# Attention kernel: scores from two f16 parts on four row groups, a third bank for the row maxima, other owners for small steps

## The chip, the cores and the metric

The program runs on one core of a Trainium2 chip. The metric is the device time of one execution in microseconds (us).

## The reference

Post-norm block on x of 8 batches x 512 tokens x 128 channels, all f32: attention with 16 heads of 8 channels and a learned periodic mask, residual and layer norm, then 8 experts of which each token takes two, residual and layer norm.

```
scores = jnp.einsum('bhqd,bhkd->bhqk', Q, K) / scale
mask = _tpms_mask(L, phase, threshold, temperature)
scores = scores + TPMS_WEIGHT * jnp.log(mask + 1e-06)[None]
attn = jax.nn.softmax(scores, axis=-1)
out = jnp.einsum('bhqk,bhkd->bhqd', attn, V)
...
x = _layernorm(x + attention(x))
x = _layernorm(x + experts(x))
```

## The kernel before, in words

Every engine has its own program, ordered by hand; semaphores join them. There are three stretches: a first stage (projections and the first maxima), the attention over 32 units, and the rest (output projection, norm, routing, experts), which the change leaves as it is but for the place of one bias.

**First stage.** For each batch b, `project` on TensorE makes q and k, and `project_v` makes v. ScalarE (`part0`, L689) rounds q and k plus bias to bf16, VectorE (`rest`, L1008) takes what is left, ScalarE (`part1`, L697) rounds that, and GpSimd (L856) subtracts once more: three bf16 parts. SyncE stores them to DRAM (`store_parts`) and loads for each unit six pairs of part of q and part of k, 48 rows (`load_part`, L260). VectorE also adds the v bias (`take_v`, L1000) and builds the mask's factors (L1035 to L1050). The masks of units 0 and 1 pass through ScalarE (`mask_exp`, `mask_ln`) and GpSimd (`clamp`, `split_mask`), and 32 row maxima are taken before the first unit starts.

**A unit** u is one head and four batches. For each of four key tiles kc, TensorE adds the mask into a score half (`add_mask`, L494: 4 matmuls on 64 columns of the array each, two at a time), adds the scores (`scores`, L503: 50 rows), and between these computes S for the maxima of unit u+2 (`s_chunk`, L421: 48 rows, written to one of the two halves of bank 2). A score matmul lies in one 64-row half of the array and the chunk behind it in the other. VectorE takes the negated row maximum of each chunk (`row_max`, L1017), 16 in a unit. TensorE turns the 16 columns of maxima into rows (`turn_max`, L426, into the half bank `misc`), VectorE splits them in two bf16 parts (`split_max`, L1025 and L1027), and SyncE writes them into rows 48 and 49 of q (`store_max`, L278), where the score matmul of the next unit subtracts them. ScalarE takes the exponential of each score half (L757), 8 of 1024 columns in a unit. `sums` (L486) multiplies the probabilities by v, two key tiles later, into the half bank `pv`; ScalarE copies it out (`copy_sums`, L764) and SyncE stores it. In two of the four key tiles `mask_arg` (L429) makes an argument for the mask of unit u+3 in `misc`, and ScalarE takes its exponential (L705); two logarithms (L713, L715) come in kc 0. GpSimd clamps and splits the mask (L862 to L876), SyncE moves it.

What sets the order around the change: each engine's hand-written list. TensorE runs in order: mask of half 0, scores and chunks of half 0, sums, mask argument, scores and chunks of half 1, mask of half 1. A chunk waits until the maximum two chunks back has been taken (L420). SyncE issues in a unit, in order: maxima, sums, mask factors, mask, q and k.

## Time and profile before

| | us |
|---|---|
| median of 3 runs (lowest to highest) | 843.65 (842.54 to 843.92) |
| the profiled execution | 846.59 |
| its span, first to last instruction | 844.8 |
| TensorE matmul busy in the span | 704.0 (83%) |
| VectorE busy | 546.5 (65%) |
| ScalarE busy | 530.1 (63%) |
| GpSimd busy | 488.0 (58%) |
| mean granted TensorE clock | 0.901 of full |

Busy time is the time that an engine works on at least one instruction; overlapping instructions count once. TensorE's ends are modelled, so neighbouring matmuls overlap in the list, and their starts say more than their lengths. The shares are averages over the three stretches, whose limits differ.

### The profile page before, as it was taken

How to read it: one execution, taken by the hardware profiler on the slowest of the kernel's cores; microseconds unless marked ns; L12 is line 12 of the kernel's file. 1: busy time of each engine (PE TensorE's matmuls, PEld its weight loads, DVE VectorE, ACT ScalarE, POOL GpSimd, SP SyncE). 2: the span in 40 equal slices, each digit the busy share in tenths (PEclk: the TensorE clock that was granted, in tenths of full speed). 3: DMA queues.
4: the chain of work that ended last, by engine and by line, in shares of the span. 5: the costliest groups of instructions: out<-in, count | busy, mean ns of one | idle time of the engine just before them, and what ended most of it. 6: DMA issues, size and time to landing. Idle time of an engine off the chain costs nothing.

```text
span 844.8 us, 17815 instructions
## 1 busy us (share of the span) xinstructions
PE 704.0 (83%) x5146; PEld 336.8 (40%) x5147; DVE 546.5 (65%) x1195; ACT 530.1 (63%) x701; POOL 488.0 (58%) x382
## 2 busy tenths in 40 slices
PE   5687998999999999999999985824699998999600
PEld 2321222222222222222222213713598888888600
DVE  5686876788878878888788506879234333443276
ACT  5523887888889888898888776712333433343315
POOL 4473564465575655756657707016677777777662
PEclk9756999999999999999999997855799999999955
DMA  5444664332323323233232212400111211113254
GB/s 200 155 165 151 188 202 120 89 76 75 78 70 85 79 75 80 66 86 82 72 79 73 52 33 87 125 7 0 41 52 51 53 50 53 50 53 50 44 174 125
DMA packets 56181, 72.70 MB, mean 86 GB/s; under 512 B 14004, under 2 KB 37044, under 8 KB 55764
## 3 DMA queue, kind: packets, MB, share of 16 engines
q1 hardware_dynamic: 50228, 60.48, 25.2%
q0 software_dynamic: 5056, 10.36, 4.8%
q10 hardware_dynamic: 864, 1.45, 0.5%
q8 instruction: 17, 0.28, 0.1%
q14 instruction: 16, 0.13, 0.1%
HBM read 36.77 MB, written 18.45 MB: 65 GB/s over the span
## 4 chain that ended last, share of the span: by engine, by line
PE 68%; DVE 11%; DMA 7%; SPq 5%; ACT 4%; POOL 3%; issue 3%; ACTq 0%; DVEq 0%; POOLq 0%
PE bank L503 14%; PE bank L494 14%; PE bank L486 13%; PE bank L640 12%; PE bank L653 7%; DMA arena<-m_parts 2%; DVE wgate L1262 2%; PE bank L429 2%; DVE arena L1191 2%; SPq L267 1%; SPq L288 1%; DMA v_all<-first_norm,arena 1%; SPq L269 1%; ACT arena L787 1%; PE bank L625 1%
## 5 line engine op out<-in xcount | busy, mean ns | idle before, releaser
L1019 DVE TENSOR_REDUCE neg_max<-bank 128x1 f32<-128x512 f32 x512 | 330.0, 686 | 86.5 <-PE bank L421 85.4
L757 ACT ACTIVATE arena<-bank 128x1024 f32<-128x1024 f32 x256 | 260.7, 1023 | 68.3 <-PE bank L494 56.2
L421 PE MATMUL bank<-arena 48*128 48x512 bf16 x512 | 168.6, 401 | 3.8 <-DVE neg_max L1019 3.1
L868 POOL TENSOR_TENSOR l_buf<-e_buf,l_buf 128x1024 f32<-128x1024 f32 x32 | 75.3, 2354 | 154.3 <-ACT e_buf L715 154.3
L503 PE MATMUL bank<-arena 50*128 50x512 bf16 x512 | 155.4, 384 | 0.0
L494 PE MATMUL bank<-mask,fold 128*64 128x512 f16 x1024 | 137.9, 388 | 8.8 <-DMA arena<-m_parts 8.0
L486 PE MATMUL bank<-arena,v_cur 128*9 128x512 f32 x1024 | 133.9, 595 | 0.1
L1231 DVE SCALAR_TENSOR_TENSOR mask<-bank,mask 128x512 f32<-128x512 f32 x78 | 53.9, 691 | 113.6 <-ACT mask L820 113.6
L640 PE MATMUL bank<-e_buf,arena 128*128 128x256 f16 x936 | 117.0, 276 | 9.8 <-DVE mask L1231 6.1
L640 PEld LDWEIGHTS bank<-e_buf,arena 128*128 x936 | 91.2, 99 | 24.1 <-issue 13.2
L820 ACT ACTIVATE mask<-bank 128x512 f32<-128x512 f32 x78 | 46.6, 597 | 86.0 <-PE bank L640 86.0
L943 POOL DMA_INDIRECT expert_rows<-l_buf,arena x78 | 77.1, 989 | 29.7 <-issue 21.0
L924 POOL DMA_INDIRECT v_all<-first_norm,arena x80 | 77.8, 973 | 27.8 <-issue 19.5
L653 PE MATMUL bank<-wdown,mask 128*128 x624 | 83.5, 277 | 0.8 <-DVE mask L1231 0.8
L494 PEld LDWEIGHTS bank<-mask,fold 128*64 128x64 f16 x1024 | 46.3, 109 | 85.3 <-issue 52.4
L503 PEld LDWEIGHTS bank<-arena 50*128 50x128 bf16 x512 | 28.5, 94 | 126.0 <-issue 66.6
L653 PEld LDWEIGHTS bank<-wdown,mask 128*128 128x128 f32 x624 | 76.7, 194 | 2.2 <-issue 1.3
L876 POOL TENSOR_TENSOR arena<-l_buf,arena 128x1024 f16<-128x1024 f32 x32 | 68.3, 2135 | 5.1 <-POOL arena L874 4.5
L421 PEld LDWEIGHTS bank<-arena 48*128 48x128 bf16 x512 | 40.9, 94 | 39.1 <-DVE neg_max L1019 17.1
L705 ACT ACTIVATE e_buf<-bank,bias 128x512 f32<-128x512 f32 x64 | 49.5, 773 | 10.9 <-PE bank L429 10.9
L713 ACT ACTIVATE l_buf<-e_buf,bias 128x1024 f32<-128x1024 f32 x32 | 36.5, 1139 | 8.0 <-POOL e_buf L862 8.0
L874 POOL CAST arena<-l_buf 128x1024 f16<-128x1024 f32 x32 | 33.2, 1036 | 8.6 <-POOL l_buf L870 8.0
(178 smaller groups left out, 717.5 us busy)
## 6 DMA issues: line engine op xcount, KB each, us to landing
mask<-arena SPq DMA_DIRECT2D x128, 128.0 KB, 2.3
arena<-qk_parts SPq DMA_DIRECT2D x60, 96.0 KB
wup<-expert_rows SPq DMA_DIRECT2D x16, 256.0 KB, 3.2
arena<-qk_parts SPq DMA_DIRECT2D x60, 64.0 KB
qk_parts<-arena SPq DMA_DIRECT2D x4, 768.0 KB, 4.3
qk_parts<-wup SPq DMA_DIRECT2D x4, 768.0 KB, 6.4
head_outputs<-o_sb SPq DMA_DIRECT2D x128, 18.0 KB
arena<-qk_parts SPq DMA_DIRECT2D x68, 32.0 KB
```

Of the source, the lines that this page charges most:

```text
L421: mm(sm[c % 2], qs[r][0:MROW, b * L + c * P:b * L + (c + 1) * P], ks[r][0:MROW, b * L:(b + 1) * L], start=True, stop=True).then_inc(S["sm_ ...
L486: last = mm(pv[32 * b:32 * b + HD + 1, :], v_cur[hpar][:, (q * QB + b) * KC + kc, :], probs[kc][:, b * L:(b + 1) * L], start=(kc == 0), st ...
L494: last = mm(st[half][64 * a:64 * a + 64, i * L:(i + 1) * L], fold[:], mk[r // 2][:, a, kc, :], start=first, stop=not first)
L503: last = mm(st[half][:, i * L:(i + 1) * L], ks[r][:, b * L + kc * P:b * L + (kc + 1) * P], qs[r][:, b * L:(b + 1) * L], start=first, stop= ...
L640: last = mm(banks[h][:, 512 * w + c * TW:512 * w + (c + 1) * TW], wpart[w][n][:, at:at + EW][:, bass.ds(e, P)], xT[r % 2][m], start=(k == ...
L653: last = mm(yp[:, 512 * n:512 * n + H], hh[h][:, c * TW + n * P:c * TW + (n + 1) * P], wdown[:, at:at + EW][:, bass.ds(e, P)], start=(2 * ...
L757: A(probs[kc][:, half * 1024:(half + 1) * 1024], st[half][:], ACT.Exp, scale=TPMS).then_inc(S["exp_done"], 1)
L868: nc.gpsimd.tensor_tensor(l_buf[:], e_buf[par][:], l_buf[:], ALU.subtract).then_inc(S["mask_sub"], 1)
L876: nc.gpsimd.tensor_tensor(lo_st[par], flat, hi_st[par], ALU.subtract).then_inc(S["mask_split"], 1)
L924: nc.gpsimd.indirect_dma_start(xs[r][n], None, x1_dram, bass.IndirectOffsetOnAxis(ap=gidx[r][:, n:n + 1].bitcast(U32), axis=0)).then_inc(s ...
L943: nc.gpsimd.indirect_dma_start(y_dram, bass.IndirectOffsetOnAxis(ap=sidx[r][:, n:n + 1].bitcast(U32), axis=0), yo[r][:, n * H:(n + 1) * H] ...
L1019: V.tensor_reduce(neg_max[:, r, c16:c16 + 1], sm[c16 % 2], AX.X, ALU.max, negate=True).then_inc(S["sm_done"], 1)
```

## The change

- q and k are kept as two f16 parts (`part0` and `rest`); `part1` and GpSimd's subtraction go. Three products remain (high x high, high x low, low x high): 24 rows, and 26 with the two rows of the maximum.
- A unit's four batches lie as two pairs, on two groups of 32 rows. The two score matmuls of a half and the two chunks behind them then address the four groups, and four different banks.
- The maxima's S rotates through three half banks (both halves of bank 2, and `misc`). `mask_arg` writes to one of these too.
- `turn_max` writes into the `pv` half bank, at the end of kc 1, after the sums of the unit before have been copied out; `sums` of kc 2 waits for the split maxima (`mt_used`).
- `copy_sums` moves from ScalarE to VectorE, between the maxima of kc 1; `split_max` follows the last maximum of kc 1.
- Units load four blocks (48 KB each) for q and k in place of six. The maxima are stored by four DMAs in place of two, and SyncE issues the sums' store ahead of them.
- First stage: three projection banks, v copied by ScalarE with its bias folded into the output bias (bv times Wo, one matmul), mask factors on GpSimd, mask factor DMAs on ScalarE's queue, v and mask arguments between the first chunks, eight part buffers in place of four.

```diff
-MROW = 6 * HD
+MROW = 3 * HD
+MS = 256.0
+S_BANK = (0, 1, 2, 0, 1, 2, 1, 2, 0, 1, 0, 1, 2, 0, 1, 2)
+S_BACK = (2, 2, 2, 2, 2, 2, 1, 1, 4, 2, 1, 1, 4, 2, 2, 2)
...
             def store_max(r):
                 for n in range(2):
-                    sp.dma_start(qs[r][MROW + n:MROW + n + 1, :], m_parts[:, r, n, :]
-                                 ).then_inc(s2["m_loaded"][r], 16)
+                    for p in range(2):
+                        sp.dma_start(qs[r][p][MROW + n:MROW + n + 1, :], m_parts[8 * p:8 * p + 8, r, n, :]
+                                     ).then_inc(s2["m_loaded"][r], 16)
...
+            def s_chunk(r, k, u, peeled):
+
+                first = peeled and u == 0
+                if k == 2 and first:
+                    pe.wait_ge(S["v_used"], 2)
+                if not first or k >= 3:
+                    pe.wait_ge(S["sm_done"], 16 * u + k - S_BACK[k])
+                p, b2, c = k % 2, k // 8, 2 * (k // 4 % 2) + k // 2 % 2
+                mm(smb[S_BANK[k]], qs[r][p][0:MROW, b2 * L + c * P:b2 * L + (c + 1) * P],
+                   ks[r][p][0:MROW, b2 * L:(b2 + 1) * L], start=True, stop=True).then_inc(S["sm_ready"], 1)
...
                 for i in range(2):
-                    b = 2 * half + i
-                    last = mm(st[half][:, i * L:(i + 1) * L], ks[r][:, b * L + kc * P:b * L + (kc + 1) * P],
-                              qs[r][:, b * L:(b + 1) * L], start=first, stop=not first)
-                    if i == 1 and not first:
-                        last.then_inc(S["st_ready"], 1)
-                    if not last_s:
-                        s_chunk(r2, kc, b, 16 * (u + 2) + 4 * kc + b)
+                    last = mm(st[half][:, i * L:(i + 1) * L], ks[r][i][:, half * L + kc * P:half * L + (kc + 1) * P],
+                              qs[r][i][:, half * L:(half + 1) * L], start=first, stop=not first)
+                if not first:
+                    last.then_inc(S["st_ready"], 1)
+                if last_s:
+                    return
+                if half == 0 and kc in (2, 3) and not (peeled and u + 3 >= NU):
+                    pe.wait_ge(S["val_used"], 6 + 2 * u + kc - 1)
+                for i in range(2):
+                    s_chunk(r2, 4 * kc + 2 * half + i, u + 2, peeled)
...
+                        if kc == 1 and not (peeled and u == NU - 1):
+                            if peeled and u == 0:
+                                pe.wait_ge(S["val_used"], 6)
+                            wait(pe, S["pv_evac"], u)
+                            turn_max((r + 1) % 4, u + 1)
...
                         for c in range(4):
+                            if kc == 1 and c == 2 and not (peeled and u == 0):
+                                copy_sums(u - 1, (r + 1) % 2, g, r)
                             if not (peeled and u >= NU - 2):
-                                row_max((r + 2) % 4, 4 * kc + c, 16 * (u + 2) + 4 * kc + c)
-                            if c == 1 and kc == 0 and not (peeled and u == NU - 1):
-                                split_max((r + 1) % 4, u + 1)
+                                row_max((r + 2) % 4, 4 * kc + c, u + 2)
+                        if kc == 1 and not (peeled and u == NU - 1):
+                            split_max((r + 1) % 4, u + 1)
```

How the instructions stand now, first on TensorE in kc 2 of a unit, before, from the first half's scores to the argument (bank0 and bank1 hold the score halves, bank2 the maxima's S, bank3 `pv` and `misc`):

```order
L503 MATMUL bank0<-arena 128x512
L421 MATMUL bank2<-arena 128x512 [waits sm_done]
L503 MATMUL bank0<-arena 128x512
L421 MATMUL bank2<-arena 128x512 [waits sm_done]
L486 MATMUL bank3<-arena,v_cur0 9x512 [waits exp_done,v_cur_ready]
L486 MATMUL bank3<-arena,v_cur0 9x512 x3
L429 MATMUL bank3<-fac1 128x512 [waits val_used]
```

The same engine and place in the changed program, from the end of kc 1 to the sums of kc 2:

```order
L439 MATMUL bank<-cpack,neg_max 16x128 [waits sm_done,pv_evac]
L509 MATMUL bank<-mask,fold 64x512 [waits exp_done,mask_loaded1]
L509 MATMUL bank<-mask,fold 64x512 x3
L518 MATMUL bank<-arena 128x512 x2
L433 MATMUL bank<-arena 128x512 [waits sm_done,val_used]
L433 MATMUL bank<-arena 128x512 [waits sm_done]
L501 MATMUL bank<-arena,v_cur 9x512 [waits mt_used,pv_evac,exp_done]
L501 MATMUL bank<-arena,v_cur 9x512 x3
```

The two scores (L518) now stand together ahead of the two chunks (L433); the turned maxima (L439) stand at the end of kc 1, wait for the copied sums, and the next sums (L501) wait for the split. On VectorE, kc 1 of a unit in the changed program (o_sb is the copied sum):

```order
L1063 TENSOR_REDUCE neg_max<-bank2 128x1 [waits sm_ready] x2
L1063 TENSOR_REDUCE neg_max<-bank3 128x1 [waits sm_ready]
L1070 COPY o_sb0<-bank3 128x512 [waits o_stored0,pv_step]
L1063 TENSOR_REDUCE neg_max<-bank2 128x1 [waits sm_ready]
L1063 TENSOR_REDUCE neg_max<-bank3 128x1 [waits sm_ready]
L1075 TENSOR_SCALAR m_parts<-bank3 16x128 [waits mt_ready]
L1077 SCALAR_TENSOR_TENSOR m_parts<-bank3,m_parts 16x128 [waits msub]
L1063 TENSOR_REDUCE neg_max<-bank2 128x1 [waits sm_ready] x4
```

Before, the split stood behind the second maximum of kc 0 and no copy was in this list. On SyncE's queue, one unit of the changed program:

```order
L304 DMA head_outputs<-o_sb 9x512 [waits pv_evac]
L304 DMA head_outputs<-o_sb 9x512 x3
L287 DMA arena<-m_parts 1x8x128 [waits mt_used]
L287 DMA arena<-m_parts 1x8x128 x3
L262 DMA fac<-mask_factors 15x8x64 [waits val_ready]
L262 DMA fac<-mask_factors 15x8x64
L297 DMA mask<-arena 64x1024 [waits mask_split,st_ready]
L297 DMA mask<-arena 64x1024 x3
L270 DMA arena<-qk_parts 24x1x1024 [waits st_ready]
L270 DMA arena<-qk_parts 24x1x1024 x3
```

Before, two DMAs of the maxima (L278) stood ahead of the sums' four (L295), and six loads closed the unit.

## Rows read from the trace of the kernel before

**Rows 1.** Busy time by stretch (windows): us, then PE, PEld, DVE, ACT, POOL, clock, DMA
```profile
300.00:313.13 13.13, 13.13 (x103) 3.57 (x100) 10.73 (x18) 11.62 (x14) 7.61 (x6) 1.00 0.30 75
...
121.00:134.10 13.10, 10.46 (x79) 2.75 (x79) 7.95 (x14) 8.20 (x11) 7.35 (x6) 1.00 0.57 184
...
470.00:500.00 30.00, 30.00 (x205) 7.15 (x205) 6.11 (x11) 21.62 (x23) 15.71 (x13) 1.00 0.17 43
```

**Rows 2.** Groups by line, 200 to 440 us: count, busy and mean, idle before and releaser
```profile
L1019 DVE TENSOR_REDUCE neg_max<-bank 128x1 f32<-128x512 f32 x293 | 188.8, 686 | 43.3 <-PE bank L421 43.3
L757 ACT ACTIVATE arena<-bank 128x1024 f32<-128x1024 f32 x147 | 149.4, 1023 | 27.6 <-PE bank L494 27.6
...
L486 PE MATMUL bank<-arena,v_cur 128*9 128x512 f32 x584 | 76.4, 595 | 0.0
```

**Rows 3.** Timeline of TensorE, 301.5 to 306.5 us: start, us, line, tile
```profile
301.26 0.39 PE L429 MATMUL bank<-fac 15*128 15x512 f16 x1
301.57 0.39 PE L503 MATMUL bank<-arena 50*128 50x512 bf16 x1
301.58 0.39 PE L421 MATMUL bank<-arena 48*128 48x512 bf16 x1
301.80 0.38 PE L503 MATMUL bank<-arena 50*128 50x512 bf16 x1
...
302.11 1.05 PE L494 MATMUL bank<-mask,fold 128*64 128x512 f16 x8
303.10 0.39 PE L503 MATMUL bank<-arena 50*128 50x512 bf16 x1
...
303.67 1.04 PE L486 MATMUL bank<-arena,v_cur 128*9 128x512 f32 x8
304.65 0.39 PE L503 MATMUL bank<-arena 50*128 50x512 bf16 x1
```

**Rows 4.** Timeline of VectorE around a split of the maxima
```profile
306.61 1.29 DVE L1019 TENSOR_REDUCE neg_max<-bank 128x1 f32<-128x512 f32 x2 [0.24 <-PE bank L421]
307.82 0.27 DVE L1025 CAST m_parts<-bank 16x128 bf16<-16x128 f32 x1
...
308.36 1.29 DVE L1019 TENSOR_REDUCE neg_max<-bank 128x1 f32<-128x512 f32 x2
```

**Rows 5.** Timeline of VectorE in the first stage: two additions of the v bias
```profile
25.25 1.27 DVE L1002 TENSOR_TENSOR v_all<-bank,rows 128x512 f32<-128x512 f32 x2
```

**Rows 6.** Timeline of ScalarE in a unit: the copy of the sums and what follows
```profile
311.99 0.59 ACT L768 COPY o_sb<-bank 128x512 f32<-128x512 f32 x1
312.52 1.02 ACT L757 ACTIVATE arena<-bank 128x1024 f32<-128x1024 f32 x1
```

**Rows 7.** SyncE's queue: last load of q and k, maxima's store; its time to landing
```profile
312.63 0.29 SPq L269 DMA_DIRECT2D arena<-qk_parts  x1
313.03 0.59 SPq L278 DMA_DIRECT2D arena<-m_parts  x1
...
DMA to landing us min/median/max: 2.2/2.7/4.1
```

**Rows 8.** Timeline of VectorE: splits of units 1, 8 and 30
```profile
76.66 0.27 DVE L1025 CAST m_parts<-bank 16x128 bf16<-16x128 f32 x1
...
176.05 0.27 DVE L1025 CAST m_parts<-bank 16x128 bf16<-16x128 f32 x1
...
465.49 0.27 DVE L1025 CAST m_parts<-bank 16x128 bf16<-16x128 f32 x1
```

**Rows 9.** Timeline of the first stage: the way of the first two masks
```profile
36.99 0.79 ACT L705 ACTIVATE e_buf<-bank,bias 128x512 f32<-128x512 f32 x1
...
39.95 4.22 POOL L856 TENSOR_TENSOR wup<-arena,wup 128x1024 bf16<-128x1024 f32 x2 [0.64 <-ACT wup L699]
...
44.26 1.04 POOL L862 TENSOR_SCALAR e_buf<-e_buf 128x1024 f32<-128x1024 f32 x1
...
62.90 2.12 POOL L876 TENSOR_TENSOR arena<-l_buf,arena 128x1024 f16<-128x1024 f32 x1
...
73.81 1.07 PE L494 MATMUL bank<-mask,fold 128*64 128x512 f16 x4 [4.56 <-DMA arena<-m_parts]
```

More of the change, by code:

```diff
@@ L165, in build @@
         wdown = sb("wdown", [P, NE * HID])
-        parts = [part.bitcast(BF16).rearrange("p (n s t) -> p n s t", n=3, s=2) for part in
-                 (arena[:, 5120:6656], arena[:, 6656:8192], wup[:, 0:1536], wup[:, 1536:3072])]
+        parts = [w[:, 1024 * i:1024 * (i + 1)].bitcast(F16).rearrange("p (k t) -> p k t", k=4)
+                 for w in (wup, wdown) for i in range(4)]
         z_all = tok_tiles(wgate[:])
@@ L334, in attend @@
                     lastg = peeled and g == NU // 4 - 1
+                    if not (peeled and u == 0):
+                        wait_alone(sp, S["sp_turn"], S["pv_evac"], u)
+                        store_o((r + 1) % 2, 2 * g + (r - 1) // 2, (r + 1) % 2)
                     if not (lastg and r == 3):
@@ L402, in project @@
             def project(b):
-                i = b % 2
                 pe.wait_ge(s2["x_loaded"][b], 16)
-                wait(pe, S["r1_ready"], b - 1)
+                wait(pe, S["r1_ready"], b - 2)
                 for s in range(2):
-                    last = mm(st[i][:, s * L:(s + 1) * L], wqkvo[:, s, :], xb[b], start=True, stop=True)
+                    last = mm(proj[b % 3][:, s * L:(s + 1) * L], wqkvo[:, s, :], xb[b], start=True, stop=True)
                 last.then_inc(S["proj_ready"], 1)
@@ L483, in sums @@
                     wait(pe, S["pv_evac"], u)
+                    if not last_turn:
+                        pe.wait_ge(S["mt_used"], u + 2)
                 hpar, q = par
@@ L525, in attend @@
                         add_mask(0, r, kc, True)
-                        scores(0, r, r2, kc, u, last_s, False)
-                        if kc == 0 and not (peeled and u == NU - 1):
-                            wait(pe, S["val_used"], 6 + 2 * u) if not (peeled and u > NU - 4) else None
-                            turn_max((r + 1) % 4, u + 1)
+                        scores(0, r, r2, kc, u, peeled, False)
                         if not (peeled and n < 2):
@@ L753, in attend @@
                         for half in range(2):
-                            if kc == 1 and half == 1 and not (peeled and u == 0):
-                                copy_sums(u - 1, (r + 1) % 2, g, r)
+                            if half == 1 and kc in (1, 2) and not (peeled and u + 3 >= NU):
+                                mask_exp(6 + 2 * u + kc - 1, u + 3, (r + 1) % 2, kc - 1, smb[2 * (kc - 1)])
                             act.wait_ge(S["st_ready"], 2 * n + half + 1)
@@ L760, in attend @@
                                 mask_ln(u + 2, r % 2, half)
-                        if kc in (1, 2) and not (peeled and u + 3 >= NU):
-                            mask_exp(6 + 2 * u + kc - 1, u + 3, (r + 1) % 2, kc - 1)
-            def copy_sums(u, par, g, r):
-                act.wait_ge(S["pv_step"], 4 * (u + 1))
-                wait(act, s2["o_stored"][par], 64 * (2 * g + (0 if r == 0 else (r - 1) // 2)) if r else 64 * (2 * g - 1))
-                nc.scalar.copy(o_sb[par][:], pv).then_inc(S["pv_evac"], 1)
             loop(act, 0, NU // 4, attend, True)
@@ L886, in _ @@
             pool.wait_ge(S["v_used"], B)
+            pool.wait_ge(S["v_ones"], 1)
             take_v(0, 0)
@@ L1008, in rest @@
             def rest(b):
-                i = b % 2
                 dve.wait_ge(S["part0_ready"], b + 1)
-                wait(dve, S["split_done"], b - 1)
                 for s, bcol in ((0, bqs[:]), (1, bqk[:, 1:2])):
-                    last = V.scalar_tensor_tensor(qkr[i][:, s, :], st[i][:, s * L:(s + 1) * L], bcol,
-                                                  parts[b % 4][:, 0, s, :], ALU.add, ALU.subtract)
+                    last = V.scalar_tensor_tensor(parts[b][:, 2 * s + 1, :], proj[b % 3][:, s * L:(s + 1) * L], bcol,
+                                                  parts[b][:, 2 * s, :], ALU.add, ALU.subtract)
@@ L1050, in _ @@
-            V.scalar_tensor_tensor(fac16[:, 1, 1], gq, SF, fac16[:, 1, 0], ALU.mult, ALU.subtract
-                                   ).then_inc(S["factors_ready"], 1)
-            take_v(0)
-            take_v(1)
-            rest(4)
-            take_v(2)
-            rest(5)
-            take_v(3)
-            rest(6)
-            rest(7)
-            for b in range(4, B):
-                take_v(b)
+                V.scalar_tensor_tensor(m_parts[:, r, 1, :], pv[0:16, 0:P], 1.0 / MS, m_parts[:, r, 0, :],
+                                       ALU.mult, ALU.subtract).then_inc(S["mt_used"], 1)
@@ L1063, in _ @@
+            rest(0)
+            rest(1)
+            dve.wait_ge(S["bvo_ready"], 1)
+            V.tensor_tensor(bob, bob, misc[:, 0:H], ALU.add).then_inc(S["bo_ready"], 1)
+            for b in range(2, B):
+                rest(b)
             dve.wait_ge(S["consts_loaded"], 16)
@@ L1066, in _ @@
             for k in range(16):
-                row_max(0, k, k)
+                row_max(0, k, 0)
             split_max(0, 0)
-            for k in range(16, 32):
-                row_max(1, k % 16, k)
+            for k in range(16):
+                row_max(1, k, 1)
             def attend(g):
```

316 lines of the change are left out of this document (161 added, 155 removed).

## The prediction

> **What bounds the kernel now.** I read the windows first, since the shares of the whole span mix three stretches. In a steady unit of 13.13 us TensorE shows 13.13 us of matmuls, VectorE 10.73, ScalarE 11.62 [rows 1]. The groups by line say the same from the other side: the maxima (L1019) and the exponentials (L757) stand idle only for TensorE, while the sums (L486) have no idle time ahead of them [rows 2]. The unit is thus bound by TensorE, and its price list comes from the starts in the timeline [rows 3]: eight mask matmuls 303.10 - 302.11 = 0.99 us, a sums step 304.65 - 303.67 = 0.98, a half's scores and chunks 302.11 - 301.57 = 0.54, a mask argument 301.57 - 301.26 = 0.31. A key tile is 0.99 + 0.98 + 0.54 + 0.57 = 3.08, four are 12.3, and two arguments (0.6) and the turned maxima (estimated 0.2) give 13.1, the whole unit.
>
> Inside the 0.54 a score and a chunk start 0.01 apart, and the next score 0.23 later [rows 3]. A pair therefore costs about 0.22, and 0.54 - 2 x 0.22 leaves 0.10 to 0.12 for going over to the next kind of matmul. The maxima cost VectorE (307.82 - 306.61) / 2 = 0.60 each when they stand back to back, and the split 308.36 - 307.82 = 0.54 [rows 4].
>
> **The packed matmuls (gain).** A half's two scores and two chunks now address four row groups. If all four run together, a half costs one 0.22 instead of two; eight halves save 8 x 0.22 = 1.76 us. The arguments gain nothing; the turned maxima, alone between two mask blocks, pay one more changeover (0.1). TensorE's floor for a unit is 13.13 - 1.76 + 0.1 = 11.5 us. The trace has no four at once. The lower bound of the gain is nothing (they run two by two, as the pairs do), the upper bound is 1.76; I take the upper one, because the nearest row, the pair on two row groups, shows both full overlap and no surcharge.
>
> The Trainium skill speaks against this in TensorE: Matmul & The Clock Gate, section Part 3: Packing small matmuls: four row tiles of 512 columns gave it 3.07 times one, not four. By that a half would cost 0.22 x 4 / 3.07 = 0.29, and an estimate of the unit is 0.5 us more than mine. The pair in this trace shows no such loss; no row has four.
>
> **The other floors.** VectorE gets the copy of the sums. Its price is not in the trace; the nearest row is the v addition from the same kind of bank, two in 1.27 us at 0.68 each, so one per 0.59 [rows 5], bounded below by ScalarE's 0.53 for the same copy, 312.52 - 311.99 [rows 6], above by 0.68. VectorE's floor is 16 x 0.60 + 0.54 + 0.6 = 10.8 us. ScalarE loses the 0.53: 11.62 - 0.53 = 11.1 at most. So three engines come to lie within 0.7 us, and what decides is how they wait for each other.
>
> **New waits in kc 1 and kc 2 (loss).** I walk the lists with these prices, 0 at the start of kc 1's mask. Scores and chunks 4, 5 start at 0.55, and VectorE starts on a chunk about 0.43 after its matmul started (0.39 for the matmul's own row [rows 3] and a little to pass the semaphore, an estimate). Their maxima end at 1.6 and 2.2. TensorE finishes the sums of the unit before at 1.75, the argument at 2.1; chunk 7 may not start before the maximum of chunk 5, so it stalls about 0.15. The copy runs 2.2 to 2.8, maxima 6 and 7 to 4.0, the split to 4.5. TensorE has turned the maxima at 3.3, does the mask and the scores of kc 2, and is at the sums at 4.35: there `mt_used` arrives at 4.6, a stall of 0.25. Behind the sums wait the argument, the other half's scores, and through them ScalarE's next exponential. The rest of the unit runs at TensorE's pace, since the third bank lets a chunk go with two maxima open. Unit: 11.5 + 0.4 = 11.9.
>
> **Maxima by four DMAs (risk).** Before, the split came in kc 0 and SyncE was the late one. Now the split ends 4.6 us after kc 1's start, and q rows are needed at the next unit's first mask, 9.2. SyncE's issue costs 0.59 for 16 pieces and 0.29 for an 8-row load [rows 7]; four stores of 8 pieces are between 1.2 and 2.4, the last one starts at 5.5 to 6.4, and lands 2.7 later at the median: 8.2 to 9.1, at the worst 4.1 later: 10.5 [rows 7]. It mostly fits, with nearly nothing left. I add 0.1. The sums' store ahead of it is ready at 2.8 and done before 4.6; q and k loads are fewer (four for six) and fall due a unit later, at no cost. The mask's way through GpSimd has 13.13 - 7.6 us to spare now [rows 1] and 4.4 then.
>
> **The attention's sum.** Unit 12.0 against 13.13: 1.13 saved. Between the splits of units 8 and 30 lie 22 steady units of 13.16; the seven before, 99.4 us, are 7.3 us over that pace [rows 8], while the expert weights and the residual input are being loaded. I count 28 units: 28 x 1.13 = 31.6. The last two, all TensorE in [rows 1] and without chunks, have only scores to pair: 8 x 0.22 less each, 3 us in sum. In the early units the maxima's store now has less room ahead of its deadline behind these loads; bounds are 0 and another 7.3; I add 3.
>
> **The first stage.** The first unit starts at 73.81, waiting for the maxima's DMA, which SyncE issues behind the masks [rows 9]. The masks' way: the second argument's exponential ends at 37.8, but GpSimd clamps only at 44.26, after the subtractions that end at 44.2; from there it is 20.8 us to the end of the second mask (65.0) and 8.8 to the first unit. Without the subtractions the clamp could go 6.4 us earlier; with factors built 5 us earlier, up to 14 if nothing else holds. Against it stand the factors' DMAs, now behind seven batches' roundings on ScalarE's queue, and the same bytes of parts to store (three blocks per batch, 6.3 MB in all by the code). I take 10, nearer to the row than to the hope. VectorE's 32 maxima (about 22 us) start when q and k of the first half have landed; with the v additions and the factors gone from its list they end before the masks do.
>
> **Sum.** -31.6 - 3 + 3 - 10 = -41.6. On the profiled execution's 846.59 this is 805.0; the runs' median stands 2.94 lower, and I predict that: 843.65 - 41.6 = 802.0 us.
>
> **Rivals.**
> 1. *No coupling.* The copy and the split find their gaps, and the unit is TensorE's 11.4 to 11.5: 28 x 0.5 = 14 less, 788. For it: slack of ScalarE and VectorE; against it: the walk above.
> 2. *Four matmuls cost more than one pair.* 0.29 for 0.22 at each half, the page's figure turned into this kernel's half: 8 x 0.07 = 0.5 a unit, 28 x 0.5 = 14 more, 816. Without the page the same case is bounded by 0.22 and 0.44 a half, and its first third gives the same.
> 3. *The first stage does not get shorter*, because the part stores (6.3 MB) or the factors' way hold the masks as before: 10 more, 812. For it: nothing of these bytes goes away; against: the clamp's clear wait in [rows 9].
> 4. *Slower: the four go two by two.* Scores 1 and 2 run as one pair, then the chunks as another. TensorE keeps its 13.13 + 0.1, while the waits of kc 1 and kc 2 stay: 13.13 + 0.1 + 0.4 = 13.65. 28 x 0.5 = 14 more than before, the last two units gain still, 3 + 3 cancel, first stage -10: 848. It decides from 0.40 us per half upward. For it: the two scores stand together and each chunk has a wait of its own ahead. Against: a chunk with such a wait starts 0.01 behind its score today [rows 3].
>
> The granted clock is no rival of weight: a window with only 10.46 of 13.10 us of matmuls still has 1.00, the upper level of 2.4 GHz [rows 1], and TensorE will be busier than that.
>
> **Chances.** Forecast (unit 11.8 to 12.3) 0.57; rival 1 0.13; rival 2 0.12; rival 3 0.12; rival 4 0.06. The range leaves out rival 4 and the far ends of the others, where the first stage gains nothing and the halves cost more as well: 783 to 824. A measurement of this kernel tells about 0.2% from no change, which is 1.7 us. Faster by more than that 0.93, within it 0.02, slower 0.05.
>
> **What would show it.** In the profile after: two scores and two chunks starting within 0.05 us, and the next block 0.34 later (right) or 0.55 (rival 4). A split of the maxima every 12.0 us. A wait of the sums for the split of 0.2 to 0.3 us a unit. First mask matmul of unit 0 at 60 to 66 us. I am wrong if the units are 12.6 or more with the four matmuls together: then a wait, most likely the maxima's store ahead of the mask, has taken TensorE's place.

## The result and the profile after

| | before | after |
|---|---|---|
| median (lowest to highest), us | 843.78 (842.54 to 845.15), 4 runs | 821.81 (821.40 to 823.32), 4 runs |
| span of the profiled execution, us | 844.8 | 819.8 |
| TensorE busy | 704.0 (83%) | 662.9 (81%) |
| VectorE busy | 546.5 (65%) | 550.8 (67%) |
| ScalarE busy | 530.1 (63%) | 510.5 (62%) |
| granted TensorE clock | 0.901 | 0.889 |

The ratio is 0.9734 (95% interval 0.9713 to 0.9755): 22.0 us less. I had predicted 802.0, that is 41.6 less, with a range of 783 to 824. The sign and the range hold; only 0.53 of the gain came. The two profiled spans differ by 25.0 us, 3 more than the medians, because the profiled execution of before (846.59) lay 2.8 above its median and that of the changed kernel 0.2 below. The accounts below are made between the two profiled spans.

The first mask matmul of unit 0 moved from 73.81 us [rows 9] to 61.25, so the first stage gave 12.6. From there to the last copy of the sums the attention took 429.1 us (to 502.96), now 416.0 (to 477.22): 13.2 less, where I expected 31.6. The rest took 341.8 and takes 342.6.

The splits of units 8 and 30 on VectorE's timeline of the changed kernel:

```profile
167.09 0.27 DVE L1075 TENSOR_SCALAR m_parts<-bank 16x128 f16<-16x128 f32 x1
...
448.34 0.27 DVE L1075 TENSOR_SCALAR m_parts<-bank 16x128 f16<-16x128 f32 x1
```

Between units 8 and 30 a unit takes (448.34 - 167.09) / 22 = 12.78 us. Before it was 13.16 from the same two units [rows 8], and I had forecast 12.0. The units are not alike: four in a row from the split at 309.08 take 11.92, 13.44, 12.43 and 13.31. The short one is the unit of my walk through the lists (11.9). Something comes on top of it in the others; over all 22 it is 0.86 us a unit. TensorE's timeline around the split at 309.08, and the start of a later unit:

```profile
300.23 0.39 PE L518 MATMUL bank<-arena 26*128 26x512 f16 x2
300.24 0.39 PE L433 MATMUL bank<-arena 24*128 24x512 f16 x2
300.55 0.62 PE L509 MATMUL bank<-mask,fold 128*64 128x512 f16 x4
302.44 0.62 PE L509 MATMUL bank<-mask,fold 128*64 128x512 f16 x4 [1.27 <-ACT arena L790]
...
306.92 0.39 PE L442 MATMUL bank<-fac 15*128 15x512 f16 x1
306.92 0.39 PE L518 MATMUL bank<-arena 26*128 26x512 f16 x2
307.14 0.66 PE L433 MATMUL bank<-arena 24*128 24x512 f16 x2
307.74 0.62 PE L509 MATMUL bank<-mask,fold 128*64 128x512 f16 x4
308.29 0.28 PE L439 MATMUL bank<-cpack,neg_max 128*16 128x128 f32 x1
308.50 0.62 PE L509 MATMUL bank<-mask,fold 128*64 128x512 f16 x4
309.05 0.39 PE L518 MATMUL bank<-arena 26*128 26x512 f16 x2
309.08 0.47 PE L433 MATMUL bank<-arena 24*128 24x512 f16 x2
309.81 1.05 PE L501 MATMUL bank<-arena,v_cur 128*9 128x512 f32 x8 [0.26 <-DVE m_parts L1077]
...
327.81 0.62 PE L509 MATMUL bank<-mask,fold 128*64 128x512 f16 x4 [1.33 <-DMA arena<-m_parts]
```

Three things are to be seen. Two scores and two chunks start within 0.01 us and the next block stands 0.32 later (300.23 to 300.55): the four run together. In kc 1 and at the start of kc 2 the blocks are longer, 307.14 to 307.74 and 309.05 to 309.81: the couplings through VectorE. And the first mask block of a unit, at 302.44 and at 327.81, stands behind a gap of 1.3 us. The second is laid to the maxima's DMA. The first is laid to an exponential, but SyncE had ended the issue of the maxima at 301.13, 1.31 ahead of it, and at 326.48, 1.33 ahead of the second: it is the same transfer. The waits of TensorE from 167 to 448 us, in total, times and longest, so have its share in the first two lines, 15.9 us or 0.72 a unit:

```profile
PE bank L509 <- ACT arena L790: 10.1, 8, 1.3
PE bank L509 <- DMA arena<-m_parts: 5.8, 7, 2.1
PE bank L501 <- DVE m_parts L1077: 4.5, 17, 0.3
```

SyncE's queue of the changed kernel, two units from one store of the sums to the next but one:

```profile
308.35 1.71 SPq L304 DMA_DIRECT2D head_outputs<-o_sb  x4
310.18 2.83 SPq L287 DMA_DIRECT2D arena<-m_parts  x4
313.39 0.91 SPq L262 DMA_DIRECT2D fac<-mask_factors  x2
315.00 2.47 SPq L297 DMA_DIRECT2D mask<-arena  x4
317.86 3.65 SPq L270 DMA_DIRECT2D arena<-qk_parts  x4
321.79 1.75 SPq L304 DMA_DIRECT2D head_outputs<-o_sb  x4
323.65 2.83 SPq L287 DMA_DIRECT2D arena<-m_parts  x4
327.02 2.45 SPq L297 DMA_DIRECT2D mask<-arena  x4
329.83 3.71 SPq L270 DMA_DIRECT2D arena<-qk_parts  x4
334.30 1.72 SPq L304 DMA_DIRECT2D head_outputs<-o_sb  x4
```

It has little room: 11.57 and 10.74 us of issuing in two units that last 25.95 us (86%), with gaps of a few tenths between the groups, two of 0.7 and 0.8. VectorE's timeline gives the other half:

```profile
319.21 0.68 DVE L1070 COPY o_sb<-bank 128x512 f32<-128x512 f32 x1
...
321.31 0.28 DVE L1077 SCALAR_TENSOR_TENSOR m_parts<-bank,m_parts 16x128 f16<-16x128 f32 x1
```

The sums were copied at 319.9, but their store began at 321.79, since the queue was at the loads until 321.5. The maxima were ready at 321.6, their first DMA was issued at 323.65, the last ended at 326.48, and the mask matmul waited until 327.81. The same stretch before, one unit of SyncE's queue:

```profile
300.12 1.23 SPq L278 DMA_DIRECT2D arena<-m_parts  x2
301.63 1.73 SPq L295 DMA_DIRECT2D head_outputs<-o_sb  x4
303.73 0.92 SPq L257 DMA_DIRECT2D fac<-mask_factors  x2
305.71 2.46 SPq L288 DMA_DIRECT2D mask<-arena  x4
```

With the six loads (3.57 us together) that is 9.9 us with the factors and 9.0 without, 9.5 in the mean of 13.16. The four larger loads cost as much as the six smaller ones, and the maxima went from 1.23 to 2.83. The queue thus rose from 9.5 to 11.15 us while the unit was to fall to 12.0. The sum alone would still fit into 12.0; it is the fixed order that makes the difference, since each group also waits for its data and pushes the groups behind it.

### The profile page after: what moved, and what is told of

It is laid out like the page before. It is cut to its first block, busy times and chain, and to the rows that moved or that the text cites. A ratio compares the mean times of both kernels' runs of the same rounds, so it can differ in the third digit from the quotient of the medians.

```text
span 819.8 us, 17841 instructions
## 1 busy us (share of the span) xinstructions
PE 662.9 (81%) x5148; PEld 324.6 (40%) x5149; DVE 550.8 (67%) x1204; ACT 510.5 (62%) x670; POOL 475.8 (58%) x391
## 4 chain that ended last, share of the span: by engine, by line
PE 48%; DVE 14%; POOL 9%; SPq 8%; issue 7%; ACT 7%; DMA 7%; ACTq 0%; POOLq 0%; DVEq 0%
PE bank L659 12%; PE bank L509 8%; PE bank L501 8%; PE bank L672 7%; PE bank L518 5%; DVE neg_max L1063 3%; POOL l_buf L917 3%; SPq L297 3%; SPq L270 3%; POOL arena L925 2%; DVE wgate L1287 2%; PE bank L409 2%; ACT arena L790 2%; DMA v_all<-first_norm,arena 2%; SPq L287 2%
## 5 line engine op out<-in xcount | busy, mean ns | idle before, releaser
L790 ACT ACTIVATE arena<-bank 128x1024 f32<-128x1024 f32 x256 | 254.3, 1027 | 59.9 <-PE bank L518 30.4
L509 PE MATMUL bank<-mask,fold 128*64 128x512 f16 x1024 | 148.4, 396 | 28.1 <-ACT arena L790 11.1
L501 PE MATMUL bank<-arena,v_cur 128*9 128x512 f32 x1024 | 136.3, 604 | 6.2 <-DVE m_parts L1077 5.1
L433 PE MATMUL bank<-arena 24*128 24x512 f16 x512 | 123.9, 404 | 2.5 <-DVE neg_max L1063 2.3
L518 PE MATMUL bank<-arena 26*128 26x512 f16 x512 | 107.7, 392 | 0.0
L659 PEld LDWEIGHTS bank<-e_buf,arena 128*128 x936 | 91.1, 99 | 24.4 <-issue 13.6
L509 PEld LDWEIGHTS bank<-mask,fold 128*64 128x64 f16 x1024 | 43.6, 110 | 91.1 <-issue 47.9
L518 PEld LDWEIGHTS bank<-arena 26*128 26x128 f16 x512 | 24.4, 91 | 114.3 <-issue 69.7
L911 POOL TENSOR_SCALAR e_buf<-e_buf 128x1024 f32<-128x1024 f32 x32 | 33.3, 1042 | 22.1 <-ACT e_buf L725 19.8
L433 PEld LDWEIGHTS bank<-arena 24*128 24x128 f16 x512 | 31.7, 92 | 26.4 <-DVE neg_max L1063 22.8
L832 ACT ACTIVATE e_buf<-bank 128x256 f16<-128x256 f32 x39 | 15.0, 384 | 36.5 <-PE bank L644 36.5
```

Source lines behind the costliest of these rows:

```text
L433: mm(smb[S_BANK[k]], qs[r][p][0:MROW, b2 * L + c * P:b2 * L + (c + 1) * P], ks[r][p][0:MROW, b2 * L:(b2 + 1) * L], start=True, stop=True). ...
L501: last = mm(pv[32 * b:32 * b + HD + 1, :], v_cur[hpar][:, (q * QB + b) * KC + kc, :], probs[kc][:, b * L:(b + 1) * L], start=(kc == 0), st ...
L509: last = mm(st[half][64 * a:64 * a + 64, i * L:(i + 1) * L], fold[:], mk[r // 2][:, a, kc, :], start=first, stop=not first)
L518: last = mm(st[half][:, i * L:(i + 1) * L], ks[r][i][:, half * L + kc * P:half * L + (kc + 1) * P], qs[r][i][:, half * L:(half + 1) * L], ...
L659: last = mm(banks[h][:, 512 * w + c * TW:512 * w + (c + 1) * TW], wpart[w][n][:, at:at + EW][:, bass.ds(e, P)], xT[r % 2][m], start=(k == ...
L790: A(probs[kc][:, half * 1024:(half + 1) * 1024], st[half][:], ACT.Exp, scale=TPMS).then_inc(S["exp_done"], 1)
```

## The experiments

Each ran beside the kernel before on its own chip, where before took 844.0 us (the first four experiments), 846.3 (the next four), 844.3 (the next two) and 843.9 (the last comparison). Medians are of two runs in the first eight, of four in the next two and of five in the last. "A unit" is the mean between the splits of units 8 and 30.

**The order of two stores.** The maxima are issued ahead of the sums:

```diff
+                    if not (lastg and r == 3):
+                        wait_alone(sp, S["sp_turn"], S["mt_used"], u + 2)
+                        store_max((r + 1) % 4)
                     if not (peeled and u == 0):
                         wait_alone(sp, S["sp_turn"], S["pv_evac"], u)
                         store_o((r + 1) % 2, 2 * g + (r - 1) // 2, (r + 1) % 2)
-                    if not (lastg and r == 3):
-                        wait_alone(sp, S["sp_turn"], S["mt_used"], u + 2)
-                        store_max((r + 1) % 4)
```

> The changed kernel with one difference: SyncE issues the four stores of the maxima ahead of the four stores of the sums (as the kernel before did), 1.8 us earlier where the queue runs late. Theory A (SyncE's issue time ahead of the maxima's store sets the unit, every second unit starts 1.3 us late for it): the splits come 12.0 to 12.3 us apart instead of 12.78, not less, since the queue's own issues with their gaps add up to about 12.2 a unit; 803 to 809 us. Theory B (the maxima land late because their transfer waits behind the bytes of q and k in the DMA engines, whatever the issue order): spacing stays above 12.6, 818 to 822 us.

Measured: 814.01 us (811.98 to 816.04), a unit 12.47. Its queue still issues without a pause to speak of:

```profile
301.00 3.62 SPq L270 DMA_DIRECT2D arena<-qk_parts  x4
304.75 2.79 SPq L287 DMA_DIRECT2D arena<-m_parts  x4
307.80 1.72 SPq L304 DMA_DIRECT2D head_outputs<-o_sb  x4
309.88 0.91 SPq L262 DMA_DIRECT2D fac<-mask_factors  x2
311.05 2.46 SPq L297 DMA_DIRECT2D mask<-arena  x4
```

Between my two expectations, so this run does not decide between them. Order alone gives 0.3 us a unit; the gaps between the queue's groups shrink to 0.1 to 0.4 us, and then its total is what remains.

**The loads out of the way.** The maxima and the sums first, then the loads of the unit before, a unit later; once with four stores of the maxima, once with two (the edit of the next experiment added).

```diff
+                    if not (peeled and u == 0) and not (lastg and r > 0):
+                        wait_alone(sp, S["sp_turn"], S["st_ready"], 8 * u)
+                        load_qk((r + 3) % 4, (2 * (g + 1) + (r - 1) // 2) if r else (2 * g + 1), (r + 1) % 2)
...
-                    if not lastg:
-                        wait_alone(sp, S["sp_turn"], S["st_ready"], 8 * (u + 1))
-                        load_qk(r, 2 * (g + 1) + r // 2, r % 2)
```

> As the run before, and the loads of q and k of unit u are issued one unit later, behind the maxima and the sums, where they still have a unit of room. Same number of issues. Theory A: the maxima now never wait in the queue, yet the queue's total is the same, so 12.0 to 12.2 a unit and 801 to 807 us. Theory B: no better than 818, as the bytes in the engines are the same.

> Two DMAs for the maxima, maxima first, q and k loads one unit later, together. Theory A: no wait for the maxima at the start of any steady unit, spacing 11.9 (the value of the undisturbed units of the changed kernel), 797 to 802 us. Theory B: above 815 us. Whatever is above 11.95 then belongs to another wait than SyncE's.

Measured: 1039.80 and 997.23 us. A miss, and a fault in my reasoning: TensorE's first block of a unit in the first of the two kernels waits for q and k themselves.

```profile
308.27 1.06 PE L509 MATMUL bank<-mask,fold 128*64 128x512 f16 x4 [6.99 <-DMA arena<-qk_parts]
```

The block that unit u leaves is loaded for unit u + 4, whose chunks read it in unit u + 2. So the loads have the time from the end of unit u to the start of unit u + 2, one unit, not two. Putting them later is no cure. Neither run says anything on the theories; they show how tight the loads' place is.

**Two stores for four.** For each of the two parts of the maxima, the two stores of 8 pieces become one DMA of 16 pieces, which goes to two rows 32 apart:

```diff
                 for n in range(2):
-                    for p in range(2):
-                        sp.dma_start(qs[r][p][MROW + n:MROW + n + 1, :], m_parts[8 * p:8 * p + 8, r, n, :]
-                                     ).then_inc(s2["m_loaded"][r], 16)
+                    dst = q_pair[r % 2][64 * (r // 2) + MROW + n:64 * (r // 2) + MROW + n + 33:32, :]
+                    sp.dma_start(dst, m_parts[:, r, n, :]).then_inc(s2["m_loaded"][r], 16)
```

> The changed kernel with the maxima stored by two DMAs of 16 pieces instead of four of 8 (both row groups by a partition step of 32); order as in the changed kernel. Theory A: 1.3 us less in the queue for each unit, so its total falls to about 10.9 and the unit to 11.9 to 12.1; 798 to 805 us. Theory B: nothing changes in what the engines carry, 817 to 822 us.

Measured: 793.04 us (791.25 to 794.83), ratio to before 0.9392; a unit 12.03. The unit is the one that theory A named, the time lies 5 us below its 798 to 805, and theory B, by which nothing would change, is out. Its queue:

```profile
300.39 1.76 SPq L303 DMA_DIRECT2D head_outputs<-o_sb  x4
302.27 1.22 SPq L287 DMA_DIRECT2D arena<-m_parts  x2
305.44 2.45 SPq L296 DMA_DIRECT2D mask<-arena  x4
308.25 3.71 SPq L270 DMA_DIRECT2D arena<-qk_parts  x4
312.73 1.71 SPq L303 DMA_DIRECT2D head_outputs<-o_sb  x4
```

The maxima cost 1.22 for 2.83, and behind them the queue has idle time again (303.49 to 305.44). The same bytes go to the same places; only the number of issues is halved. Nearly all of TensorE's wait for the maxima's DMA is gone; from 167 to 430 us the view of its waits has one line left:

```profile
PE bank L500 <- DVE m_parts L1076: 3.0, 12, 0.3
```

Against the profile of the changed kernel the last copy of the sums comes 28.7 us earlier, at 448.56: 16.7 are the 22 steady units, 8.3 the seven early ones, 3.7 the first unit's start (57.57 for 61.25). The last two I had not counted on, which is why the time fell below the expectation. Of the 3.7, 2.1 is not the edit's: GpSimd's first clamp stands at 31.76 for 33.89, ahead of anything that the edit touches. From the clamp to the first mask matmul it is 27.3 us in every kernel with four stores and 25.8 in this one, and this 1.5 is the edit's.

**Are the four matmuls worth it?** On top of this kernel, the two pairs of batches lie side by side on the same 26 rows, so that only two row groups are used; each score is followed by its chunk.

```diff
-                if not first:
-                    last.then_inc(S["st_ready"], 1)
...
+                    if i == 1 and not first:
+                        last.then_inc(S["st_ready"], 1)
+                    if not last_s:
...
+                        s_chunk(r2, 4 * kc + 2 * half + i, u + 2, peeled)
```

> The run with two maxima DMAs (793 us, units of 12.05) with one difference: a unit's two pairs of batches lie side by side on the same 26 rows, so that score, chunk, score, chunk address only two row groups, as in the kernel before. Data, DMAs and products are the same. Theory A (the four groups are what took TensorE's time down): a half's four matmuls take two slots of 0.22 again, 1.76 us a unit; TensorE's floor is 13.2 and the unit 13.2 to 13.6: 825 to 838 us. Rival C (the unit is now held by waits between the engines, and packing only fills the pauses): below 12.6 a unit, under 810 us.

Measured: 823.96 us (823.81 to 824.11), ratio to before 0.9743, a unit 13.03. Both lie just under theory A (825 to 838, 13.2 to 13.6) and far from rival C. TensorE's timeline:

```profile
305.29 0.39 PE L517 MATMUL bank<-arena 26*128 26x512 f16 x1
305.29 0.39 PE L432 MATMUL bank<-arena 24*128 24x512 f16 x1
305.51 0.37 PE L517 MATMUL bank<-arena 26*128 26x512 f16 x1
305.52 0.37 PE L432 MATMUL bank<-arena 24*128 24x512 f16 x1
```

The second pair starts 0.22 behind the first, as before [rows 3]. Using four groups is thus worth 1.0 us a unit, not 8 x 0.22 = 1.76. With a slower TensorE the waits for VectorE shrink and pay back the rest: the view of TensorE's waits is empty for this kernel, and from the scores of kc 2 (305.29) to the sums (305.89) it is 0.60, nearly the 0.54 of two pairs and a changeover.

**Who copies the sums.** The copy goes back to ScalarE, into kc 1 ahead of the argument's exponential:

```diff
+                            if half == 1 and kc == 1 and not (peeled and u == 0):
+                                copy_sums(u - 1, (r + 1) % 2, g, r)
...
-                            if kc == 1 and c == 2 and not (peeled and u == 0):
-                                copy_sums(u - 1, (r + 1) % 2, g, r)
```

> The run with two maxima DMAs, and the copy of the sums back on ScalarE, in kc 1 ahead of the mask's exponential and of the second half's, as the maxima's turn now needs it early. VectorE has 0.6 us less, ScalarE 0.53 more and gets to the copy only after the exponential of kc 1's first half, which ends 1 us after VectorE's copy would. Theory A (the turn of the maxima waits for the copy, and sums wait for the split): the turn moves 0.7 to 1.0 us later and the unit to 12.3 to 13.0: 800 to 820 us. Rival D (the place of the copy is indifferent, since TensorE's own list fills the unit): within 3 us of 793.

Measured: 810.65 us (808.32 to 812.99), a unit 12.53, as theory A had it (12.3 to 13.0, 800 to 820). The turn of the maxima now waits for the copy:

```profile
312.55 0.28 PE L438 MATMUL bank<-cpack,neg_max 128*16 128x128 f32 x1 [0.68 <-ACT o_sb L800]
```

ScalarE copies only at 311.89, behind the exponential of the scores that began at 310.99. So the copy on VectorE is worth 0.5 us a unit as part of this change, though VectorE is then slightly the busier of the two (246.7 against 243.7 us in the 22 steady units of the kernel with two stores). The place of the copy counts, not the engine's total.

**The chain of the first stage.** Three chained subtractions on GpSimd, whose results nothing reads, stand ahead of the first clamp:

```diff
+            pool.wait_ge(S["val_used"], 2)
+            for i in range(3):
+                plink(G.tensor_tensor(l_buf[:], e_buf[0][:], e_buf[0][:], ALU.subtract))
```

> The run with two maxima DMAs, and three extra subtractions of 128 x 1024 on GpSimd ahead of the first clamp of the mask (their result is not used), 2.1 us each and chained: 6.5 us, the time for which GpSimd's third-part subtractions kept the clamp waiting in the kernel before. Theory A (the first unit's start hangs on the way of the first two masks through GpSimd): the first unit starts 6 to 6.5 us later and the whole run takes 799 to 800 us. Rival E (it hangs on q and k's loads and the 32 maxima, or on SyncE): under 2 us later, 793 to 795 us.

Measured: 800.00 us (797.58 to 802.43). That is where theory A had it, but the interval of its ratio to before overlaps that of the kernel without the subtractions, so the trace has to show the delay:

```profile
33.16 5.84 POOL L932 TENSOR_TENSOR l_buf<-e_buf 128x1024 f32<-128x1024 f32 x3 [14.98 <-ACT e_buf L724]
39.09 1.04 POOL L910 TENSOR_SCALAR e_buf<-e_buf 128x1024 f32<-128x1024 f32 x1
```

The subtractions start where the clamp would have stood, and the clamp comes 5.9 us later. The first mask matmul comes at 64.32, 25.2 us after the clamp, where it is 25.8 in the kernels with two stores and no delay. So 5.3 of the 5.9 us arrive at the first unit: the masks' way through GpSimd sets it. Without the subtractions the clamp itself stands anywhere from 30.99 to 34.46 in the profiles of the other variants, and in those with two stores the first mask matmul follows it by 25.80 to 25.84 us (26.27 in the pairs' kernel), which says the same.

**The input for the residual.** SyncE loads it in unit 3, in one large DMA; here it is loaded in quarters, in the last group of units.

```diff
-                        else:
-                            sp.dma_start(xbo[:], a["x_tok"].rearrange("(t p) c -> p t c", p=P)
...
+                    if lastg:
+                        sp.dma_start(xbo[:, 8 * r:8 * r + 8, :],
+                                     a["x_tok"][8 * r * P:8 * (r + 1) * P, :].rearrange("(t p) c -> p t c", p=P)
```

> The run with two maxima DMAs, and the residual input (2 MB in 512-byte pieces), whose single issue holds SyncE's queue for some 10 us in unit 3, moved to the last four units in four parts, where no q and k are loaded any more. Theory A (SyncE's queue delays the units): the unit with 14.7 us falls to about 12, 2.5 to 3 us saved in all, 790 to 791 us, if the last units keep room in the queue for it; if they do not, up to 3 us come back there. Rival (the early units are slow from the engines' bytes of the expert weights): no change, 793.

Measured: 791.14 us (790.45 to 791.83). The unit between the splits of units 5 and 6, 14.70 us with the load in its old place, takes 11.92. The load's own issue is short, 0.83 us at 106.83 in the kernel without this edit, not the 10 us that I wrote. It is the issues behind it that take longer: the mask's four 4.40 for 2.45 us and the next sums' 3.05 for 1.75. (In the kernel before, the sums' stores right behind this load took 11.45 us.) But other early units differ by more than the 2.8 us between profiles with the same list on SyncE (12.71 and 16.13 us between the splits of units 3 and 4, without and with the subtractions of the run above, which touch only the first stage), and the median is within 2 us of the kernel without this edit.

**The last tenths of the steady unit.** On top of that, the maxima ahead of the sums again; and on top of this, the split ahead of the last maximum of kc 1.

```diff
                                 copy_sums(u - 1, (r + 1) % 2, g, r)
+                            if kc == 1 and c == 3 and not (peeled and u == NU - 1):
+                                split_max((r + 1) % 4, u + 1)
                             if not (peeled and u >= NU - 2):
                                 row_max((r + 2) % 4, 4 * kc + c, u + 2)
-                        if kc == 1 and not (peeled and u == NU - 1):
-                            split_max((r + 1) % 4, u + 1)
```

> Two maxima DMAs, residual input late (791 us), and the maxima stored ahead of the sums. What is still open: the units alternate between 11.92 and 12.17 us. Theory A (the rest is SyncE's queue too): all units 11.92, 28 x 0.13 = 3 to 4 us less, 787 to 788 us. Theory F (the 0.25 is a wait between TensorE, ScalarE and VectorE that the queue has no part in): 790 to 792 us.

> The run before, and VectorE splits the maxima ahead of the last maximum of kc 1 instead of behind it, 0.6 us earlier. Theory A2 (a unit of 11.92 still holds the waits of kc 1 and kc 2 of the prediction: chunk 7 for the maximum of chunk 5, and 0.25 to 0.4 of the sums for the split): the second one goes, the unit falls by 0.2 to 0.4 to 11.5 to 11.7, 8 us less than the run before. Theory G (TensorE's list alone gives 11.9, and the idle time that shows is only the changeover between kinds of matmul): same time within 1.5 us.

Measured: 793.49 us (789.77 to 794.00) and 792.83 us (790.77 to 793.05), so neither improves on 791 to 793. In the first all steady units take 11.92, as theory A had it: the 0.1 us left beside 12.03 was the maxima's DMA. Its 787 to 788 us did not come, since an early unit lost it again; the one between the splits at 94.50 and 112.04 took 17.5 us, where the mask matmul at 97.26 waited 3.27 us for the mask's DMA. In the second the unit is 11.97. Its time is that of theory G, but not for G's reason: the sums do start sooner behind the scores of kc 2, after 0.51 us (310.71 to 311.22) instead of 0.68 (302.90 to 303.58 in the first). But the second half of kc 2, from the argument to the next mask block, takes 0.76 (312.20 to 312.96) instead of 0.54 (304.56 to 305.10), and in it a chunk's weight load waits for a maximum:

```profile
312.64 0.09 PEld L433 LDWEIGHTS bank<-arena 24*128 24x128 f16 x1 [0.33 <-DVE neg_max L1063]
```

In the first run no such wait stands at this place. So the coupling of TensorE and VectorE in kc 1 and kc 2 is one loop, and moving one step moves the wait, here a step later.

**The best version beside the changed kernel.** Two stores for four, and the residual's input in the last group, in five rounds on one chip.

> The variant with the maxima stored by two DMAs and the residual input loaded in the last group, beside the changed kernel itself on one chip. Theory A (SyncE's queue is what the steady units and the early unit waited for): 791 us (788 to 795), steady units 11.9 to 12.1 us, a ratio to the kernel before of 0.938 (0.935 to 0.942), and 30 us (27 to 33) below the changed kernel. Theory B (part of the gain seen so far was the luck of the first units' loads): 796 to 803, under 25 below the changed kernel.

> The changed kernel once more, on the same chip as the best variant. Both theories: 822 us (820 to 824), steady units 12.8 us, a ratio to the kernel before of 0.973 to 0.976.

Measured: 793.30 us (790.76 to 794.10), ratio to before 0.9387 (0.9364 to 0.9410); the changed kernel 819.59 (819.39 to 819.99), 0.9707 (0.9687 to 0.9727). Units of 12.03 and 12.75. The version gains 26.3 us on the changed kernel, a little less than theory A asked (27 to 33) and more than theory B's 25, with the units that theory A named; the median is inside its 788 to 795. The 3.3 us between its fastest and its slowest run are more than the 2.8 us that the residual's input had cost one unit (14.70 for 11.92), so whether that edit helps stays open. The changed kernel lies 24.3 us below before here, where the first four runs gave 22.0; its 819.59 is just outside the 820 to 824 that I expected, and its ratio below 0.973 to 0.976.

## Why the prediction came out as it did

**What bounds the kernel.** Right as far as it went: TensorE, by starts. What I did not read was SyncE's queue as a sum. I took single rows of it for latencies and never added them up; 9.5 of 13.16 us would have shown that a unit of 12.0 leaves 2.5 for whatever the change adds and for the waits between the groups.

**The packed matmuls, "I take the upper one".** Right in price: the half costs 0.32 for 0.54 (300.23 to 300.55), 0.22 less, 1.76 a unit. Rival 4 (two by two) is what the pairs' experiment looks like, not the change. Rival 2's 0.29 is not there either: 0.32 includes going over to the next kind of matmul, for which I had 0.10 to 0.12, so four cost what a pair costs. The Trainium skill (TensorE: Matmul & The Clock Gate, Part 3: Packing small matmuls) gives 3.07 times one matmul for four row tiles of 512 columns. By it, as an estimate, the half would be 0.29 and the changeover, about 0.40. This trace, with 0.32, does not agree.

**TensorE's floor and the waits, 11.5 + 0.4.** Their sum is right, 11.92 in undisturbed units, but by luck: two errors cancel. A key tile without an argument is 0.98 + 0.33 + 0.98 + 0.32 = 2.61; an argument now starts together with the scores (306.92) and costs 0.22, not 0.3. The turn costs 0.21 itself, and the mask block that it splits takes 0.55 + 0.55 for 0.98, so 0.33 in all. That makes 4 x 2.61 + 2 x 0.22 + 0.33 = 11.21. The waits are larger than 0.15 + 0.25: the chunks of kc 1 take 0.60 for 0.32, of which 0.28 is the wait of chunk 7, and from the scores of kc 2 to the sums it is 0.76 for 0.32, 0.44. Sum 0.72, giving 11.9. The pairs' kernel fits this: 11.21 + 1.76 is 12.97, and its shortest units are 12.96, without waits. That is why four groups gain 1.0 net, and why rival 1 (no coupling, 788) was not to be had.

**"Maxima by four DMAs (risk)", plus 0.1.** This is the step that failed. It measured 0.86 us a unit, 12.78 for 11.92: 0.75 of it went with two stores for four (12.03), the last 0.11 with the maxima ahead of the sums. I had bounded the four stores by 1.2 and 2.4 us. The upper end was 0.59 each, the price of 16 pieces, and the lower end 0.29, which was the cheapest of a unit's six loads (0.29 to 0.85). They cost 2.83, since a store of 8 pieces is 0.63 to issue and about 0.1 lies between two. And I wrote that the loads of q and k are fewer and fall due a unit later, "at no cost", and that the sums' store would be done before the maxima are ready. The four loads cost 3.7 us of queue, as much as the six, and stand exactly before the sums' store, which began 1.9 us after its data was ready and pushed the maxima with it. The sentence with which the prediction would be wrong (units of 12.6 or more with the four matmuls together, the maxima's store ahead of the mask) is what happened, with 12.78. That the time still lies in my range is therefore luck. Its upper end left room for rivals 2 and 3, a dearer half and a first stage without gain; neither came, and the risk that I had priced at 0.1 filled that room.

**The attention's sum.** Steady units: 22 x 1.13 = 24.9 expected, 289.4 - 281.3 = 8.2 had. The early seven units: 99.4 us before, 97.1 after, 2.3 gained where the sum (6 x 1.13 - 3) has 3.8. The two ends of the attention together gave the rest of the 13.2, 2.7, against 3 for the last two units; the split stands elsewhere in the unit now, so the start and the end cannot be priced apart by it. The 3 us for the early units was the right kind of allowance, but too small: these units wait for transfers (99.08 with 3.16 us for a mask, and 127.11 again), and two stores for four gave 8.3 us there.

**The first stage, -10.** -12.6, 10.4 of it by the mechanism named. The first clamp came at 33.89 for 44.26, 10.4 earlier; from there to the end of the second mask it is 20.9 us, as before (20.8); from that to the first unit 6.4 for 8.8, which I had not counted. The delay experiment shows the chain. The size is less sure than the chain: the clamp of the variants, whose programs are alike up to there, moves by 3.5 us between profiles, and of before there is one profile. Rival 3 is out.

**The sum.** -12.56 - 8.19 - 2.33 - 2.66 + 0.74 (the rest) = -25.00 on the profiled spans; the medians show 22.0, and 24.3 in the second comparison. 22 steady units of 12.03 would have given 16.7 more.

## What to carry to other kernels

Add up the issue time of each DMA queue per turn of a steady loop, as one does for an engine: a queue at 70% of a turn is no free resource when the turn is to shrink, and splitting each small store in two more than doubled its price here (1.22 to 2.83). Leave room for the waits between the queue's groups too: 11.15 us of issuing in a turn of 12.0 left too little for them. When engines are within some tenths of each other, a change of one engine's price is paid back in part by the waits, so walk the lists with the new prices, and then test the walk with the step most distant from the engines, the transfer that closes the loop. A transfer that has a place in a queue has a deadline by what reads it, and moving it back by a turn needs the reader looked up first.

## What the runs showed that I had not expected

- For these small stores the price on SyncE's queue goes by the issue and not by the pieces. A store of the maxima with 8 pieces of 256 bytes takes 0.635 us (median of 128), with 16 pieces 0.572 (median of 64): halving the pieces made it no cheaper at all. The Trainium skill says in DMA: Bandwidth & Descriptors, section Issuing engines are not separate DMA queues, that initiating on several engines only saves the sequencer's time, "usually small relative to the DMA itself". Here it set the unit's time: 0.75 us in each unit hung on it. No run here tried a second queue.
- One DMA may address two rows of the destination that lie 32 partitions apart, at the price of a plain one (0.572 us, against 0.589 for 16 pieces to one row in the kernel before, median of 64).
- A large load makes the issues behind it on the same queue longer, not its own: see the residual's input above.
- TensorE stays at the lower clock for longer in the first unit than before. The windows of both, from the first mask matmul on, show 1.2 GHz for all of it after (0.50), and a part at 2.4 GHz before (0.75):

```profile
73.80:86.00 12.20, 11.99 (x65) 3.06 (x66) 7.97 (x14) 8.12 (x9) 5.18 (x4) 0.75 0.49 176
```

```profile
61.20:74.00 12.80, 12.36 (x55) 2.35 (x55) 6.90 (x12) 7.82 (x9) 6.30 (x4) 0.50 0.01 2
```

  In finer windows before has 0.50 up to 78 us and 1.00 from 80 us, 6 us after its first mask matmul; after has 0.50 up to 74 us and 1.00 from 76 us, 15 us after it. The end of each first stage had run at 0.50 as well, with TensorE busy for 7.51 of 9.00 us before and 8.72 of 12.00 after. Why one recovers sooner was not tried; an eight-matmul mask block takes 1.92 us there instead of 1.05.
